# A fused convolution and expert block: GpSimd takes units 0 and 1, half 1's squares go to PSUM, the outputs leave in another order and on two store queues

### What is the reference?

```python
x = x + _L0_conv_ref(_ln_c(x), p2, p3, p4, w6, w7)
t = _to_tokens(x)
t = t + _L0_ffn_ref(_ln_t(t), router_w, router_b, expert_w, expert_b)
x = _from_tokens(t, x)

def _L0_ffn_ref(x, router_w, router_b, expert_w, expert_b):
    router_probs = jax.nn.softmax(x @ router_w + router_b, axis=-1)
    top_p, top_i = jax.lax.top_k(router_probs, K)          # K = 2 of E = 8
    top_p = top_p / jnp.sum(top_p, axis=-1, keepdims=True)
    expert_out = jnp.einsum('bnd,edc->bnec', x, expert_w) + expert_b
    gathered = jnp.take_along_axis(expert_out, top_i[..., None], axis=2)
    return jnp.einsum('bnk,bnkc->bnc', top_p, gathered)
```

### What was edited?

- GpSimd gates units 0, 1 and 3 to 9 (before: 2 to 9), and ScalarE copies units 0 and 1 out of their banks between the statistics of half 0. VectorE gates units 2 and 10 to 15.
- ScalarE writes half 1's squares into the PSUM banks 2 and 3, which units 0 and 1 have left, and VectorE sums them from there; TensorE's products of units 4 and 5 wait for these sums.
- VectorE's order at the end: units 10 to 13, the output add of packs 0 and 1, units 14 and 15, one paired sum (tile 7), then the output adds of packs 2 and 3. TensorE sums tile 1 ahead of the products of pack 2, and tile 2 ahead of those of pack 3.
- Tile 6 is not paired: its eight parts go through eight transposes.
- The second of pack 3's two stores is issued by ScalarE instead of SyncE.

```diff
--- before.py
+++ after.py
@@ -36,10 +36,10 @@
     QE = QUADS * E
 
 
-    POOL_UNITS = [2, 3, 4, 5, 6, 7, 8, 9]
+    POOL_UNITS = [0, 1, 3, 4, 5, 6, 7, 8, 9]
     VECTOR_UNITS = [v for v in range(N) if v not in POOL_UNITS]
     SUM_ORDER = [0, 1, 2, 3, 4, 5, 6, 7]
-    PAIRED = {2: "gpsimd", 3: "vector"}
+    PAIRED = {2 * SH: "gpsimd", 2 * SH + 1: "gpsimd", PACKS * SH - 1: "vector"}
     Y_ORDER = [0, 1, 2]
     G_SCALE = float(S) ** -0.5 * float(CK) ** -0.5
     EPS_C, EPS_T = 1e-6, 1e-5
@@ -108,7 +108,7 @@
 
         GQ = TH * QUADS
         GB = GQ // SMALL_BANKS
-        sq2 = sb("sq2", [128, HALVES, GQ, C])
+        sq2 = sb("sq2", [128, GQ, C])
         ss2 = sb("ss2", [128, HALVES, GQ])
         ln2 = sb("ln2", [128, HALVES, GQ])
         y2 = sb("y2", [128, HALVES, GQ])
@@ -150,6 +150,7 @@
         Y_GROUPS = [(0, 2), (2, 1), (3, 1)]
         ps_y = [bank[0], bank[1], bank[6]]
         ps_route = bank[6]
+        ps_squares = [bank[2], bank[3]]
 
         ps_p = [[bank[2 + n] for n in range(QUADS)] for _ in range(PACKS)]
         ps_w = bank[7]
@@ -237,6 +238,11 @@
                 return {"y": y2, "n": n2, "w": w1r, "r": rstd2}[name][:, h, :]
             at = 4 * GB * E + "ynwr".index(name) * GQ
             return ps_route[:, at:at + GQ]
+
+        def squared(h, b):
+            if h == 0:
+                return sq2[:, b * GB:(b + 1) * GB, :]
+            return ps_squares[b][:, 0:GB * C].rearrange("p (g c) -> p g c", c=C)
 
         def product_bank(unit):
             return ps_p[unit // QUADS][unit % QUADS]
@@ -307,7 +313,7 @@
                 for p in range(p0, p0 + n):
                     back = turn(p) * C
                     sp.dma_start(out_v[0:128 - back, p, :], out_sb[back:128, p, :]).then_inc(d_out, 16)
-                    if back:
+                    if back and p < PACKS - 1:
                         sp.dma_start(out_v[128 - back:128, p, :], out_sb[0:back, p, :]).then_inc(d_out, 16)
             sp.wait_ge(d_out, 16 * (PACKS + HALVES))
 
@@ -375,10 +381,10 @@
                                    ALU.mult).then_inc(s_gate, 1)
 
             gates(0)
-            for unit in POOL_UNITS[:6]:
+            for unit in POOL_UNITS[:7]:
                 gate_products(unit)
             gates(1)
-            for unit in POOL_UNITS[6:]:
+            for unit in POOL_UNITS[7:]:
                 gate_products(unit)
             for t in range(SH):
                 paired_sum(pool, "gpsimd", 2 * SH + t)
@@ -444,8 +450,11 @@
 
             def square2(p):
                 h, b = p // PH, p % PH
+                if h == 1:
+
+                    act.wait_ge(s_pcopy, b + 1)
                 act.wait_ge(s_small, SMALL_BANKS * h + b + 1)
-                act.activation(sq2[:, h, b * GB:(b + 1) * GB, :].rearrange("p (t n) c -> p t (n c)", n=QUADS),
+                act.activation(squared(h, b).rearrange("p (t n) c -> p t (n c)", n=QUADS),
                                small_centred(h, b), ACT.Square, scale=float(C) ** -0.5).then_inc(s_sq2, 1)
 
             def rstd_start2(h):
@@ -482,18 +491,23 @@
             square2(0)
             square2(1)
             rstd_start2(0)
+            for unit in POOL_UNITS[:2]:
+                product_copy(unit)
             second_weight(0)
             second_pack(1)
             square2(2)
             square2(3)
             gates_out(0)
             rstd_start2(1)
-            for unit in POOL_UNITS[:4]:
+            for unit in POOL_UNITS[2:6]:
                 product_copy(unit)
             second_weight(1)
-            for unit in POOL_UNITS[4:]:
+            for unit in POOL_UNITS[6:]:
                 product_copy(unit)
             gates_out(1)
+
+            act.wait_ge(s_outv, len(Y_GROUPS))
+            act.dma_start(out_v[128 - C:128, PACKS - 1, :], out_sb[0:C, PACKS - 1, :]).then_inc(d_out, 16)
 
         @block.vector
         def _(dve):
@@ -607,7 +621,7 @@
             def square_sums2(p):
                 h, b = p // PH, p % PH
                 dve.wait_ge(s_sq2, SMALL_BANKS * h + b + 1)
-                dve.tensor_reduce(ss2[:, h, b * GB:(b + 1) * GB], sq2[:, h, b * GB:(b + 1) * GB, :], AX.X,
+                dve.tensor_reduce(ss2[:, h, b * GB:(b + 1) * GB], squared(h, b), AX.X,
                                   ALU.add).then_inc(s_ss2, 1)
 
             def deviations2(h):
@@ -788,10 +802,9 @@
             in_step(0, mixed)
             scaled_weights(0)
             in_step(0, scaled_gates)
-            gate_products(0)
             square_sums2(2)
             square_sums2(3)
-            gate_products(1)
+            gate_products(VECTOR_UNITS[0])
             deviations2(1)
             in_step(1, scaled_logits, logits, largest, below_largest, first_keys, first_key, first_choice,
                     without_first, second_largest, second_equals, second_keys, second_key, second_choice,
@@ -800,12 +813,14 @@
             in_step(1, mixed)
             scaled_weights(1)
             in_step(1, scaled_gates)
-            for unit in VECTOR_UNITS[2:]:
+            for unit in VECTOR_UNITS[1:-2]:
                 gate_products(unit)
-            for t in range(SH):
-                paired_sum(dve, "vector", 3 * SH + t)
-            for g in Y_ORDER:
-                finish(g)
+            finish(0)
+            for unit in VECTOR_UNITS[-2:]:
+                gate_products(unit)
+            paired_sum(dve, "vector", PACKS * SH - 1)
+            finish(1)
+            finish(2)
 
         @block.tensor
         def _(pe):
@@ -954,6 +969,8 @@
                             for o in range(PACKS):
                                 if product_bank(unit) is ps_conv[o]:
                                     wait_t1(pe, o)
+                            if unit // QUADS == 1 and n < len(ps_squares):
+                                pe.wait_ge(s_ss2, PACKS)
                             before = [v for v in range(unit) if product_bank(v) is product_bank(unit)]
                             if before and before[-1] in POOL_UNITS:
                                 pe.wait_ge(s_pcopy, POOL_UNITS.index(before[-1]) + 1)
@@ -970,9 +987,9 @@
                 tile = h * TH + t
                 g = y_group_of(tile)
                 col = (tile - Y_GROUPS[g][0] * SH) * TOK
-                by = PAIRED.get(tile // SH)
+                by = PAIRED.get(tile)
                 if by:
-                    pe.wait_ge(s_pair[by], tile % SH + 1)
+                    pe.wait_ge(s_pair[by], [o for o in PAIRED if PAIRED[o] == by].index(tile) + 1)
                 else:
                     for n in range(QUADS):
                         wait_gated(pe, tile // SH * QUADS + n)
@@ -1019,11 +1036,11 @@
             bias(0)
             expert_products(1)
             expert_sum(0, 0)
+            expert_sum(0, 1)
             expert_products(2)
-            expert_sum(0, 1)
+            expert_sum(0, 2)
             expert_products(3, range(0, 2))
             expert_products(3, range(2, QUADS))
-            expert_sum(0, 2)
             expert_sum(0, 3)
             gates_turned(1)
             bias(1)
```

### What does the profiler show before the change?

One profiled execution on the slowest core, in us unless ns is written; L12 is line 12 of the kernel. 1 busy time (PEld: TensorE's weight loads), 2 busy tenths in 40 slices (PEclk: granted clock), 3 DMA queues, 4 the chain that ended last, 5 costly groups with the idle time before them and its releaser, 6 DMA issues.

```text
span 51.3 us, 1740 instructions
## 1 busy us (share of the span) xinstructions
PE 43.0 (84%) x686; PEld 33.4 (65%) x686; DVE 36.1 (70%) x120; ACT 16.6 (32%) x47; POOL 19.3 (38%) x46
## 2 busy tenths in 40 slices
PE   0899999894999999999959999997799998896000
PEld 0887389692677967679728678774687876883000
DVE  0203968978587999616299999989997379899000
ACT  4502563195300043034500427484957000100000
POOL 4780000000999920000000003049999998910000
PEclk9999999999999999999999999999999999999999
DMA  0485202223000000000000000000000000000561
GB/s 0 125 252 106 36 5 91 30 81 84 1 0 13 0 0 13 0 0 0 0 0 13 6 0 0 0 0 0 0 0 13 0 0 0 6 0 0 176 190 43
DMA packets 3541, 1.65 MB, mean 32 GB/s; under 512 B 2158, under 2 KB 3534, under 8 KB 3534
## 3 DMA queue, kind: packets, MB, share of 16 engines
q1 hardware_dynamic: 3534, 1.55, 11.7%
HBM read 1.02 MB, written 0.52 MB: 30 GB/s over the span
## 4 chain that ended last, share of the span: by engine, by line
PE 46%; DVE 23%; issue 11%; ACT 6%; POOL 4%; DVEq 1%; POOLq 0%
PE bank L832 11%; PE bank L815 7%; PE bank L963 6%; PE bank L882 6%; DVE gated L729 5%; PE bank L982 4%; PE bank L862 3%; PE bank L990 3%; POOL gated L367 3%; PE bank L907 3%; PE bank L848 2%; DVE out_sb L737 2%; DVE ss L610 2%; DVE xc_tok L512 1%; DVE z_tok L580 1%
## 5 line engine op out<-in xcount | busy, mean ns | idle before, releaser
L367 POOL TENSOR_TENSOR gated<-p_copy,gater 128x512 f32<-128x512 f32 x8 | 8.1, 1049 | 2.9 <-ACT p_copy L468 2.9
L963 PE MATMUL bank<-we,t 32*128 32x256 f32 x64 | 7.5, 407 | 0.0
L982 PE MATMUL bank<-ident,gated 128*128 128x128 f32 x48 | 6.3, 278 | 0.6 <-POOL gated L367 0.6
L882 PE MATMUL bank<-xn,m_t 32*32 32x240 f32 (+3 forms) x224 | 6.1, 353 | 0.5 <-DVE m_t L550 0.5
L982 PEld LDWEIGHTS bank<-ident,gated 128*128 128x128 f32 x48 | 5.2, 141 | 2.0 <-issue 1.6
L340 POOL TENSOR_TENSOR q_sb<-xn,p_sb 128x240 f32<-128x240 f32 x4 | 2.8, 703 | 9.3 <-DVE z_tok L580 9.2
L729 DVE TENSOR_TENSOR gated<-bank,gater 128x512 f32<-128x512 f32 x8 | 5.1, 682 | 1.4 <-PE bank L963 1.4
L963 PEld LDWEIGHTS bank<-we,t 32*128 32x128 f32 x64 | 4.8, 183 | 1.5 <-issue 1.0
L832 PE MATMUL bank<-z_tok,xn_tok 32*32 32x224 f32 (+3 forms) x256 | 5.6, 310 | 0.2 <-DVE z_tok L580 0.2
L990 PEld LDWEIGHTS bank<-ident 128*128 128x128 f32 x24 | 3.9, 235 | 2.6 <-POOL ident L318 1.5
L373 POOL TENSOR_TENSOR gate<-mix,w1st 128x128 f32<-128x128 f32 x2 | 0.8, 411 | 12.5 <-DVE mix L717 12.5
(11 more groups left out here) (104 smaller groups left out, 63.3 us busy)
## 6 DMA issues: line engine op xcount, KB each, us to landing
x_sb<-in_x_dram SPq DMA_DIRECT2D x2, 128.0 KB, 2.2
x_sb<-in_x_dram SPq DMA_DIRECT2D x1, 256.0 KB, 2.9
out_dram<-out_sb SPq DMA_DIRECT2D x2, 128.0 KB, 1.8
out_dram<-out_sb SPq DMA_DIRECT2D x2, 96.0 KB, 1.8
wr_sb<-in_L_ffn_expert_w_dram SPq DMA_DIRECT2D x4, 32.0 KB
p_sb<-in_L_conv_p_dram SPq DMA_DIRECT2D x1, 128.0 KB
w_sb<-in_L_conv_w_dram SPq DMA_DIRECT2D x1, 112.0 KB
w_sb<-in_L_conv_w_dram SPq DMA_DIRECT2D x1, 84.0 KB
```

Of the source, the lines that this page charges most:

```text
L367: pool.tensor_tensor(unit_slot(unit), p_copy[:, k, :, :, :], unit_gates(unit), ALU.mult).then_inc(s_srp, 1)
L882: ins = pe.matmul(ps_conv[p][slot * C:(slot + 1) * C, 0:S] .rearrange("p (y w) -> p y w", w=W)[:, :, w0:w1], m_t[rows, h, p % PH, d, :], x ...
L963: ins = pe.matmul(product_bank(unit)[:, half * EC:(half + 1) * EC], t1[rows, p, half * TOK:(half + 1) * TOK], we[rows, :], start=True, sto ...
L982: ins = pe.matmul(ps_y[g][:, col:col + TOK], part.rearrange("p n c -> p (n c)"), ident[:, :], start=first, stop=(tile == last_summed(g) an ...
```

### How long did it take before?

| | |
|---|---|
| time, median of 3 runs | 53.39 us (53.29 to 53.48) |
| profiled execution | 53.5 us, span 51.3 us |
| granted TensorE clock, mean | 0.998 |
| TensorE matmul busy | 43.0 us (84%) |
| VectorE busy | 36.1 us (70%) |
| GpSimd busy | 19.3 us (38%) |
| ScalarE busy | 16.6 us (32%) |
| chain that ended last | PE 46%, DVE 23%, issue 11%, ACT 6%, POOL 4% |

### What did the forecast say?

It took SyncE's row of six stores and TensorE's bias and transposes before the last add to bound the end. Last add near 48.1, last store 48.2, plus 2.03 gave 50.2, 1.1 us off 51.3: 52.2 us, range 51.5 to 53.0.

### Faster or slower?

Run time went down by 3.3%.

| | before | after |
|---|---|---|
| time, median | 53.44 us (53.29 to 53.48, 4 runs) | 51.73 us (51.72 to 51.78, 4 runs) |
| ratio, 95% interval | | 0.967 (0.965 to 0.969) |
| span of the profiled execution | 51.3 us | 49.7 us |
| TensorE matmul busy | 43.0 us | 42.2 us |
| VectorE busy | 36.1 us | 34.0 us |

The kernel is 3.3% faster (1.7 us); 52.2 us had been forecast. The granted TensorE clock is at its upper level (2.4 GHz) in both profiles, with a mean of 0.998 before and 1.0 after, so nothing of the difference is the clock's.

A forecast was written before the change was run, and what follows sets the result against it.

The forecast's parts named there:

- The stores: End of kernel: packs 0 and 1 leave early, the last issue starts 0.1 us behind the last add, not 1.7; worth 1.6 us.
- the second queue: End of kernel: pack 3's two stores, alone left behind the last add, are issued on two queues, side by side.
- The sums of half 1: Ahead of the last add: tile 6 unpaired gives TensorE 20 transposes instead of 16, adding about 0.5 us.
- the saving: VectorE's late work: one 0.68 us unit and one paired sum fewer; units 14 and 15 end near 45.2, so little reaches TensorE.
- TensorE must wait for unit 7, but the bias starts as before: Before pack 3's products: unit 7 ends near 39.6, the products start about 0.5 us late, the bias is unmoved.
- The sum: Total: last add near 48.1, last store issued 48.2, end 50.2, 1.1 us off the 51.3, so 52.2 us from 53.39.
- The way to slower: GpSimd's units 0 and 1 against VectorE's half 1 work, 0.5 to 1 us per meeting, plus unit 7's wait: 53.8 us; slower 0.06.

### Why was the prediction right in its main term, and where its other terms missed?

**What made the kernel faster.** The end of the kernel before was set by the row of six output stores that SyncE issues one behind the other, 0.43 to 0.45 us each, and by what delays the first of them. The change starts that row while the engines still compute. The main cause is the output add of packs 0 and 1, which now comes early, so that their three stores leave before the sums end. With the tail of the change alone (the output add of packs 0 and 1 ahead of VectorE's last two units, and pack 3's second store on ScalarE) the kernel before went from 53.50 to 52.29 us. With tile 6 unpaired on top it took 52.04 us, and the whole change takes 51.73. Added in this order, the tail is 1.2 us (0.9 to 1.6 by the interval), tile 6 about 0.25 (within the noise of the times, but the last add ended 0.27 us earlier), the new shares of GpSimd and VectorE with the squares in banks and TensorE's order 0.3. In another order the parts are priced otherwise, since they overlap: the changed kernel with its tail put back took 52.51 (0.8 for the tail), and with tile 6 paired again 52.21 (0.5 for tile 6).

**The stores: right in kind and sign, a bit large.** The forecast had the last issue 0.1 us behind the last add instead of 1.7, and then 2.03 us to the end as before; worth 1.6 us. The last issue did start at once (47.27 us behind an add that ended at 47.24). But 2.4 us followed, so from the last add to the end 3.71 us became 2.46: 1.25 us. The missing part is the second queue. It was expected to hide a whole issue. ScalarE's store of 32 KB took 2.0 us to land where SyncE's take 1.6 to 1.7, and with both stores on SyncE the kernel took 51.50 us, not slower. The Trainium skill, DMA: Bandwidth & Descriptors, section "Issuing engines are not separate DMA queues", says that starting DMAs from several engines saves only the time of the issuing sequencer. The runs show no saving beyond that, and here even those 0.4 us were given back in the landing.

**The sums of half 1: the term that was mis-sized, with the wrong sign.** The forecast priced four further transposes at 0.5 us, from the kernel before's row of 16 transposes in 2.18 us, 0.14 each. That row was not free of waits. Before the change TensorE's last four transposes waited for VectorE's second paired sum, which came late since the first had taken 1.76 us; 20 transposes without a wait took 2.35 us, under 0.12 each, so that 16 would have taken 1.9. So the row grew by 0.17 us and not by 0.5, and VectorE's paired sums shrank from 2.36 to 0.69 us in the stretch that holds both TensorE and the first store. Of this, 1.08 us is that the sum which is left does not run beside GpSimd's any more (1.76 against 0.68), and the rest is the sum that is gone. The forecast knew of the 1.76 us but had the saving mostly fail to reach TensorE. Pairing tile 6 again in the changed kernel cost 0.5 us (52.21 us): TensorE then waited 0.50 us for VectorE ahead of that tile's sum, and again 0.2 us ahead of the next.

**"TensorE must wait for unit 7, but the bias starts as before": half right.** The forecast had unit 7 end near 39.6 and pack 3's products start about 0.5 us late. Unit 7 ended at 39.64, TensorE waited 1.21 us for it, and the products started 0.67 us late (40.78 against 40.11). The bias started 0.42 us earlier than before all the same, at 43.44 against 43.86. The forecast moved tile 2's sum ahead of the products and saw the wait, but not that GpSimd, done with unit 3 earlier, lets TensorE sum tile 0 from 35.0 instead of 36.3, so that the sums of two tiles are out of the way by 36.9. The first two lines are of the kernel before (tile 0 and tile 1), the third is of the changed one (pack 2's products, behind both tiles):

```profile
36.28 1.06 PE L982 MATMUL bank<-ident,gated 128*128 128x128 f32 x8 [0.61 <-POOL gated L367]
39.09 1.10 PE L982 MATMUL bank<-ident,gated 128*128 128x128 f32 x8
36.87 1.70 PE L980 MATMUL bank<-we,t 32*128 32x256 f32 x16
```

Tiles 0 and 1 and pack 2's products are done at 38.57 instead of 40.19, which is 1.6 us ahead. The wait of 1.2 us then takes three quarters of that, and 0.4 us reach the bias. The wait is not the loss that it looks like, either: with tile 2's sum put back behind the products the wait was gone, the products took 2.02 us instead of 1.16, held at the banks, and the bias started at 43.39. The kernel with the old shares, squares and order, but with the tail and tile 6 as in the change, took 52.04 us, so the new ones together are worth 0.3 us.

**The sum.** The last add was forecast at 48.1 and ended at 47.24 (0.9 us early: the bias 0.4, the transposes 0.3, the step from the last transpose to the end of the add 0.1). From there to the end 2.1 was forecast and 2.5 measured. The forecast's own sum also gives 52.3 (53.39 - 1.1) where it says 52.2. The errors partly cancel, which leaves 51.73 against 52.2, inside the range of 51.5 to 53.0. The mechanism of the main gain was right. That the total came within 0.5 us is in part luck, since the unpaired tile had the wrong sign, the bias moved where it was forecast to stand still, and the second queue brought nothing.

**The way to slower did not come.** It had GpSimd's units 0 and 1 and VectorE's gates and square sums of half 1 hold each other up, 0.5 to 1 us for each of two meetings. The square sums did run beside units 0 and 1. They read banks now and took 424 ns each, against 402 before from SBUF without GpSimd beside them, and GpSimd's units took 1.05 us each as before. The gates could not meet units 0 and 1, which ended at 33.39, and the routing of half 1 ended 0.1 us earlier than before (gates from 38.19 instead of 38.31 us).

**What stays open.** No run left half 1's squares in SBUF with GpSimd gating units 0 and 1, so whether the banks kept the square sums from being held up is not shown, and the 0.3 us of shares, squares and order are not split further. Why ScalarE's store landed later is not shown either: it left together with SyncE's store of 96 KB in every run that had it. That VectorE's long paired sum was held up by GpSimd is borne out by its time falling from 1.76 to 0.69 us in each run in which it began when GpSimd's were over or nearly so; in no run did such a sum begin in the midst of GpSimd's again.

### What carries over to other kernels?

Where small stores are issued one behind the other at the end, read the row of issues from its first, not from the last add: here three of six stores could leave 2 to 3 us before the end of the sums, and that was most of the 1.2 us (of 1.7) that the tail brought. A mean per instruction that is taken from a row with waits in it overprices added work; take it from a stretch that has none, or compare what the engine waited for. A helper sum on one engine that saves four instructions on another pays only while that other engine does not end up waiting for it.

### What did the runs show of the hardware?

- An add of two SBUF operands on VectorE (128x512, fp32) took 1758 ns when it began 1.2 us before the end of GpSimd's adds of the same kind, and 679 to 693 ns when it began as they ended or later. A product of two SBUF operands of 128x64 on VectorE took 376 ns beside a product on GpSimd, and the next one, of the same shape, 212 ns. VectorE's products of a bank with the gates took 673 to 692 ns whether GpSimd worked or not. The Trainium skill, GPSIMD Engine Reference, section "1. Specifications", names contention with VectorE instructions that have two SBUF inputs; the traces agree.
- A store of 32 KB issued by ScalarE needed 2.0 us from issue to landing in all five profiles that have one, and SyncE's of the same size 1.6 to 1.7 us. This cancelled what the second queue saved in issue time. In all five it left together with a store of 96 KB by SyncE, so whether the issuing engine or the company made it longer is open.
